# The experts' down products as one fp32 pass, tanh combine weights and respaced tail steps in a transformer block on eight cores

## The diff under test

The down weights are loaded as plain fp32 (`w_down`) and are no longer split; the hidden activations aren't split either, so the ScalarE and GpSimd steps called `hidden` go, and a down product is one fp32 matmul instead of three fp32r passes. `LAG` goes from 10 to 8 and the hidden ring from 16 to 32 buffers. The weighing of the first half's units moves from VectorE to GpSimd; that of the second half stays on VectorE. The combine weights are formed with two tanh on ScalarE in place of exponentials (one of which was a power on GpSimd). The tail's VectorE steps are cut shorter, and the table is spaced anew.

```diff
     GP = 3
     GC = DH + 1
     NM = NE * NF
-    LAG = 10
-    NA = 8
+    LAG = 8
     NGU = 4
-    FIRST_WEIGHED = (3, 5)
+    FIRST_WEIGHED = (4, 7)
     WPARTS = 2
...
-        w_hi = fb("w_hi", [P, NE, 3 * FF], F32R)
-        w_lo = fb("w_lo", [P, NE, 3 * FF], F32R)
-        w_raw = fb("w_raw", [P, 2, 3 * FF])
+        w_hi = fb("w_hi", [P, NE, 2 * FF], F32R)
+        w_lo = fb("w_lo", [P, NE, 2 * FF], F32R)
+        w_raw = fb("w_raw", [P, 2, 2 * FF])
+        w_down = fb("w_down", [P, NE, FF])
         t512 = fb("t512", [P, NT, D])
         xf = fb("xf", [P, NT, D])
...
-        NH = 16
+        NH = 32
         hid = fb("hid", [P, NH, HT])
...
+        th = fb("th", [P, 3, TPH * (E + 1)])
         comb = fb("comb", [P, TPH, E])
         combT = fb("combT", [TPH * E, P])
         h2_hi = fb("h2_hi", [P, T], F32R)
         h2_lo = fb("h2_lo", [P, T], F32R)
-        act_hi = fb("act_hi", [P, NA, HT], F32R)
-        act_lo = fb("act_lo", [P, NA, HT], F32R)
         dT = fb("dT", [P, T])
@@ -385,12 +384,12 @@
 
 
 
-        TAIL = (("context_rows", 1, 3), ("output_projection", 6, 4), ("residual", 6, 4), ("rms", 7, 6),
-                ("rms_root", 7, 6), ("rms_scale", 9, 7), ("h2_rows", 13, 8), ("h2_rest", 14, 10),
-                ("logits", 15, 10), ("best_logit", 15, 11), ("logits_exp", 15, 11), ("find_first", 17, 11),
-                ("find_second", 20, 11), ("difference", 22, 12), ("difference_exp", 23, 12),
-                ("block_residual", 24, 24), ("shares", 24, 13), ("combine", 25, 14),
-                ("combine_rows", 29, 17), ("combine_out", 30, 17))
+        TAIL = (("context_rows", 1, 4), ("output_projection", 3, 5), ("residual", 4, 5), ("rms", 5, 6),
+                ("rms_root", 7, 6), ("rms_scale", 9, 7), ("h2_rows", 10, 10), ("h2_rest", 12, 12),
+                ("logits", 12, 11), ("best_logit", 13, 11), ("find_first", 14, 11), ("second_logit", 15, 12),
+                ("logits_tanh", 17, 12), ("find_second", 16, 12), ("second_place", 17, 13), ("halves", 18, 13),
+                ("exponents", 19, 15), ("difference", 20, 15), ("difference_tanh", 22, 19),
+                ("block_residual", 21, 26), ("combine", 23, 19), ("combine_rows", 24, 21), ("combine_out", 25, 21))
         LAST_SLOT = max(at for _, at, _ in TAIL)
         FIRST_TAIL = (NP + 2) * NU + 4
@@ -444,9 +443,6 @@
                         if weighed % NM >= NF:
                             steps.append(("weigh", weighed, 0))
                         weighed += 1
-                while hidden < min(u - 1, max(weighed - (u < 2 * NM), NF)):
-                    steps.append(("hidden", hidden, 0))
-                    hidden += 1
                 if u >= LAG:
                     steps.append(("down", u - LAG, 0))
...
             sp.wait_ge(s_oT, 1)
             for e in range(2):
-                sp.dma_start(w_raw[:, e, :], w_experts[:, e, :]).then_inc(s_we[e], 16)
+                sp.dma_start(w_raw[:, e, :], w_experts[:, e, 0:2 * FF]).then_inc(s_we[e], 16)
...
                 sp.wait_ge(s_wlo, WPARTS * (e - 1))
-                sp.dma_start(w_raw[:, e % 2, :], w_experts[:, e, :]).then_inc(s_we[e % 2], 16)
+                sp.dma_start(w_raw[:, e % 2, :], w_experts[:, e, 0:2 * FF]).then_inc(s_we[e % 2], 16)
+                if e == 2:
+                    sp.dma_start(w_down[:, :, :], w_experts[:, :, 2 * FF:3 * FF]).then_inc(s_wd, 16)
...
+                piece = slice(i * 2 * FF // WPARTS, (i + 1) * 2 * FF // WPARTS)
                 pool.tensor_tensor(w_lo[:, e, piece], w_raw[:, e % 2, piece], w_hi[:, e, piece], ALU.subtract).then_inc(s_wlo, 1)
 
-            def hidden_low(u):
-
-                pool.wait_ge(s_ahi, u + 1)
-                pool.tensor_tensor(act_lo[:, u % NA, :], hid[:, u % NH, :], act_hi[:, u % NA, :], ALU.subtract).then_inc(s_alo, 1)
+            def weigh(u):
+                h, e = u // NM, u % NM // NF - 1
+                if u % NF == 0 and e % (E // 4) == 0:
+                    pool.wait_ge(s_cld[h][e // (E // 4)], 16 * (E // 4))
+                pool.wait_ge(s_prod, u + 1)
+                pool.tensor_tensor(hid[:, u % NH, :], hid[:, u % NH, :], cb[h][:, e].rearrange("p t n -> p (t n)"), ALU.mult).then_inc(s_wtd[h], 1)
 
             for kind, a, b in order:
                 if kind == "split":
@@ -707,17 +706,14 @@
...
                 elif kind == "block_residual":
 
                     mine = slice(a * TPH, (a + 1) * TPH)
                     pool.wait_ge(s_x3, (a + 1) * TPH)
...
-                elif kind == "hidden":
-                    hidden_low(a)
+                elif kind == "weigh" and a < NM:
+                    weigh(a)
 
         @block.scalar
         def _(act):
...
-            def hidden_high(u):
-                if u % NM < NF:
-
-                    act.wait_ge(s_prod, u + 1)
-                else:
-                    act.wait_ge(s_wtd, u + 1 - (u // NM + 1) * NF)
-                if u >= NA:
-
-                    act.wait_ge(s_dn, u - NA + 1)
-                act.activation(act_hi[:, u % NA, :], hid[:, u % NH, :], ACT.Copy).then_inc(s_ahi, 1)
-
             for kind, a, b in order:
                 if kind == "place_q":
...
                     h2_rows_out(a)
-                elif kind == "logits_exp":
+                elif kind == "logits_tanh":
                     act.wait_ge(s_lgm, a + 1)
-                    act.activation(rt[:, 1], rt[:, 0], ACT.Exp).then_inc(s_lge, 1)
-                elif kind == "difference_exp" and a == 0:
-                    act.wait_ge(s_dd, 1)
-                    act.activation(r1[:, 5, :], r1[:, 4, :], ACT.Exp).then_inc(s_de, 1)
+                    act.activation(th[:, 0], lg_less[:, :], ACT.Tanh, scale=0.5).then_inc(s_lge, 1)
+                elif kind == "difference_tanh":
+                    act.wait_ge(s_dd, a + 1)
+                    act.activation(r1[:, 5, :], r1[:, 4, :], ACT.Tanh, scale=0.5).then_inc(s_de, 1)
                 elif kind == "silu":
                     silu(a)
-                elif kind == "hidden":
-                    hidden_high(a)
                 elif kind == "down_out":
                     act.wait_ge(s_dn, (a + 1) * NM)
@@ -1170,52 +1153,53 @@
             def wide(i):
                 return r1[:, i, :].unsqueeze(2).broadcast_to([P, TPH, E])
 
+            def first_of(pick):
+                link(dve.tensor_reduce(r1[:, 1, :], pick, AX, ALU.max))
+                link(dve.tensor_tensor(pick, pick, wide(1), ALU.is_equal))
+
             def best_logit(h):
                 u = ("logits", h, 0)
                 dve.wait_ge(s_ring, place_of[u] + 1)
                 lg = ring_bank(u)[:, 0:TPH * E].rearrange("p (t e) -> p t e", t=TPH)
                 link(dve.tensor_reduce(r1[:, 1, :], lg, AX, ALU.max))
-                link(dve.tensor_tensor(rt[:, 0], lg, wide(1), ALU.subtract))
+                link(dve.tensor_tensor(less, lg, wide(1), ALU.subtract))
                 dve.sem_inc(s_rel_dve, 1)
+
+            def find_first():
+                link(dve.scalar_tensor_tensor(rt[:, 2], less, 0.0, rank[:, :, :], ALU.is_ge, ALU.mult))
+                first_of(rt[:, 2])
+
+            def second_logit():
+                link(dve.scalar_tensor_tensor(rt[:, 3], rt[:, 2], -3e38, less, ALU.mult, ALU.add))
+                link(dve.tensor_reduce(second, rt[:, 3], AX, ALU.max))
                 dve.sem_inc(s_lgm, 1)
 
-
-            def first_of(pick):
-                link(dve.tensor_reduce(r1[:, 1, :], pick, AX, ALU.max))
-                link(dve.tensor_tensor(pick, pick, wide(1), ALU.is_equal))
-
-            def find_first():
-                link(dve.scalar_tensor_tensor(rt[:, 2], rt[:, 0], 0.0, rank[:, :, :], ALU.is_ge, ALU.mult))
-                first_of(rt[:, 2])
-
             def find_second():
-
-                link(dve.scalar_tensor_tensor(rt[:, 3], rt[:, 2], -3e38, rt[:, 0], ALU.mult, ALU.add))
-                link(dve.tensor_reduce(r1[:, 3, :], rt[:, 3], AX, ALU.max))
-                link(dve.tensor_tensor(rt[:, 4], rt[:, 3], wide(3), ALU.is_equal))
+                link(dve.tensor_tensor(rt[:, 4], rt[:, 3], second.unsqueeze(2).broadcast_to([P, TPH, E]), ALU.is_equal))
                 link(dve.tensor_tensor(rt[:, 4], rt[:, 4], rank[:, :, :], ALU.mult))
-                first_of(rt[:, 4])
-
-            def difference(h):
+
+            def halves():
+                link(dve.tensor_tensor(rt[:, 0], rt[:, 2], rt[:, 4], ALU.add))
+                link(dve.tensor_tensor(rt[:, 1], rt[:, 4], rt[:, 2], ALU.subtract))
+                link(dve.tensor_scalar(rt[:, 0], rt[:, 0], 0.5, None, ALU.mult))
+
+            def exponents(h):
 
                 dve.wait_ge(s_lge, h + 1)
-                link(dve.tensor_reduce(r1[:, 2, :], rt[:, 1], AX, ALU.add))
+                link(dve.tensor_scalar(th[:, 1], th[:, 0], -1.0, 1.0, ALU.mult, ALU.add))
+                link(dve.reciprocal(th[:, 1], th[:, 1]))
+                link(dve.scalar_tensor_tensor(th[:, 2], th[:, 0], 1.0, th[:, 1], ALU.add, ALU.mult))
+
```

(71 more changed lines are left out.)

## The program it belongs to

```python
h2 = rmsnorm(X, norm2_w).reshape(B * S, d)
logits = h2 @ router_w
probs = jax.nn.softmax(logits, axis=-1)
topw, topi = jax.lax.top_k(probs, TOP_K)
topw = jax.nn.softmax(topw, axis=-1)
combine = jnp.sum(jax.nn.one_hot(topi, N_EXPERTS, dtype=h2.dtype) * topw[..., None], axis=1)
shared = swiglu(h2, sh_gate, sh_up, sh_down)
gate = jnp.einsum('td,edf->etf', h2, e_gate)
up = jnp.einsum('td,edf->etf', h2, e_up)
eout = jnp.einsum('etf,efd->etd', jax.nn.silu(gate) * up, e_down)
spec = jnp.einsum('etd,te->td', eout, combine)
moe_out = (shared + spec).reshape(B, S, d)
return X + moe_out
```

## The kernel as it stood

| what | us |
|---|---|
| time, median of 3 runs (240.45 to 241.65) | 241.4 |
| the profiled execution's own time | 239.71 |
| its span, first to last instruction, slowest core | 238.0 |
| TensorE busy (share of the span) | 195.8 (82%) |
| VectorE busy | 170.6 (72%) |
| ScalarE busy | 109.7 (46%) |
| GpSimd busy | 139.1 (58%) |

### Profiler output for the unedited kernel

How to read it: one execution, slowest core, us unless ns; L and a number is a source line. 1 busy time by engine, 2 the same in 40 slices (tenths; PEclk the granted TensorE clock), 3 DMA queues, 4 the chain that set the end, 5 groups by cost and what they waited for, 6 DMA issues and landing times.

```text
span 238.0 us, 3761 instructions; the slowest of 8 cores (234.8 to 238.0 us)
## 1 busy us (share of the span) xinstructions
PE 195.8 (82%) x1269; PEld 126.9 (53%) x1269; DVE 170.6 (72%) x373; ACT 109.7 (46%) x216; POOL 139.1 (58%) x224
## 2 busy tenths in 40 slices
PE   7796159999999786978788888898888849599993
PEld 7545013434589685924223333343336849499992
DVE  3565899999699863053876787787885576977990
ACT  2227210100211036152647878788689467465760
POOL 2160599595799991030037757758585364466992
PEclk9889555999999997597997999999999988979997
DMA  5200000000000000220590122211220600005001
GB/s 120 82 0 0 1 0 3 0 1 0 0 0 3 0 0 0 53 83 13 163 155 9 60 66 69 66 34 44 61 67 9 172 0 0 0 17 165 3 0 44
DMA packets 9826, 9.32 MB, mean 39 GB/s; under 512 B 1312, under 2 KB 8240, under 8 KB 9808
## 3 DMA queue, kind: packets, MB, share of 16 engines
q1 hardware_dynamic: 9520, 8.69, 13.7%
q10 hardware_dynamic: 288, 0.39, 0.9%
HBM read 7.82 MB, written 1.26 MB: 38 GB/s over the span
## 4 chain that ended last, share of the span: by engine, by line
DVE 40%; PE 34%; POOL 8%; issue 6%; DMA 5%; ACT 5%; DVEq 0%; POOLq 0%; ACTq 0%; SPq 0%
DVE negm L1135 10%; POOL act_lo L698 6%; DVE sh L1057 4%; DVE sprod L1055 4%; PE psum L1353 3%; PE psum L1494 3%; DMA wmod_sb<-wmod 3%; PE psum L1313 3%; PE psum L1534 2%; DMA cb_first<-combine_rows 2%; DVE tb L1038 2%; DVE lm L1029 2%; PE psum L1563 2%; DVE tmp L1028 2%; ACT tb L786 2%
## 5 line engine op out<-in xcount | busy, mean ns | idle before, releaser
L1135 DVE TENSOR_REDUCE negm<-psum 128x1 f32<-128x512 f32 x64 | 40.9, 685 | 11.3 <-PE psum L1494 9.9
L698 POOL TENSOR_TENSOR act_lo<-hid,act_hi 128x256 fp32r<-128x256 f32 x36 | 28.6, 817 | 16.4 <-ACT act_hi L892 16.4
L843 ACT ACTIVATE ex<-psum 128x1024 f32<-128x1024 f32 x32 | 31.8, 1020 | 4.2 <-PE psum L1519 4.0
L1534 PE MATMUL psum<-ex,v_ext 128*32 128x256 f32 x256 | 21.3, 406 | 2.6 <-ACT ex L843 2.5
L1494 PE MATMUL psum<-ks,qs 64*128 64x512 bf16 x64 | 22.6, 394 | 0.7 <-DVE ks L1126 0.4
L1563 PE MATMUL psum<-h_hi,w_hi 128*128 128x256 f32 x72 | 21.7, 301 | 0.4 <-DVE hid L1237 0.4
L1237 DVE TENSOR_TENSOR hid<-psum,ex 128x256 f32<-128x256 f32 x36 | 14.9, 417 | 8.6 <-ACT ex L881 8.3
L1564 PE MATMUL psum<-h_hi,w_lo 128*128 128x256 f32 x72 | 21.0, 292 | 0.0
L1565 PE MATMUL psum<-h_lo,w_hi 128*128 128x256 f32 x72 | 21.0, 292 | 0.0
L892 ACT ACTIVATE act_hi<-hid 128x256 fp32r<-128x256 f32 x36 | 15.0, 416 | 13.1 <-DVE hid L1244 10.8
L1346 PE MATMUL psum<-amp,ident 128*128 128x512 f32 x16 | 11.6, 880 | 9.5 <-POOL amp L624 9.5
(11 more groups left out here) (258 smaller groups left out, 458.8 us busy)
## 6 DMA issues: line engine op xcount, KB each, us to landing
w_raw<-w_experts SPq DMA_DIRECT2D x9, 384.0 KB, 3.4
cb_first<-combine_rows SPq DMA_DIRECT2D x8, 128.0 KB, 3.6
ex<-combine_rows SPq DMA_DIRECT2D x8, 128.0 KB, 3.2
score_rows<-parts SPq DMA_DIRECT2D x2, 240.0 KB, 2.6
qs<-score_rows SPq DMA_DIRECT2D x2, 240.0 KB, 4.7
ks<-score_rows SPq DMA_DIRECT2D x2, 240.0 KB, 6.3
wmod_sb<-wmod ACTq DMA_DIRECT2D x1, 384.0 KB, 6.2
score_rows<-parts SPq DMA_DIRECT2D x2, 160.0 KB, 2.1
```

Source lines behind the costliest of these rows:

```text
L698: pool.tensor_tensor(act_lo[:, u % NA, :], hid[:, u % NH, :], act_hi[:, u % NA, :], ALU.subtract).then_inc(s_alo, 1)
L843: act.activation(ex[:, n % NX], psum[:, 3 + 2 * (n % 2):5 + 2 * (n % 2), :], ACT.Exp, scale=SCALE).then_inc(s_ex, 1)
L1135: dve.tensor_reduce(negm[:, w % 2, i // 2, i % 2:i % 2 + 1], ring_bank(u), AX, ALU.max, negate=True).then_inc(s_rel_dve, 1)
L1534: last = pe.matmul(bank(7)[at:at + 32, 0:HT], v_ext[:, 2 * j + i, 2 * p + g, :], ex[:, n % NX, g, half_of(i)], start=first, stop=final, ti ...
```

## Timing with the edit

Faster: a run takes 1.0% less time than it did.

The changed kernel takes 238.56 us (median of 4 runs, 237.78 to 238.84), the kernel before 241.27 us in the same comparison. The ratio is 0.9895 with a 95% interval of 0.9851 to 0.9938. It is faster by 2.7 us, where 6 us were forecast.

What follows compares the result with a forecast made beforehand. Expert units bound by TensorE only part of the time, with two gaps and GpSimd's remainders at the end. 182 + 41.5 + 3 + 2 gives 228.5 against 234 us; with 0.5 us from attention, 6 us off: 235.4 us, range 231.5 to 238.8.

Steps and rivals of the forecast that it cites:

- 6 us were forecast: Whole kernel: 5.5 us off the span up to the last down product, plus 0.5 us from the attention windows.
- several slots sooner: First half's tail: its combine weights were to come several slots sooner, listed among the gains with no separate size.
- 0.5 us gained in the attention windows: Attention windows: splitting a third fewer weights relieves ScalarE and GpSimd, put at 0.5 us.
- the first expert unit at 182 us: Start of the expert units: about 182 us, the base to which their work and leftover idle were added.
- The rival that was named: Expert units: GpSimd's weighings wait for the load, both gaps stay, longer down products add 3.5 us; about 243.5 us; slower 0.05.
- Down product: Expert units: fp32 product about 0.45 us against 0.35 us for three fp32r passes, 3.5 us more over 36 units.
- Gaps: TensorE near idle 190 to 195 us, half idle 205 to 210 us; much of both to go, 2 us idle left.
- The weighing's move to GpSimd: First half's expert units: GpSimd waits for the combine weights' load in place of VectorE, whose wait goes.
- The wait that it was to remove: First gap: VectorE waits 4.7 us for the first half's combine weights, with the second half's tail behind it.

## Looking back

### Why the prediction was only half right

**Main cause.** The span is cut at the first and last row maximum that VectorE takes in the attention windows, the first gate product of the expert units and the last down product; times are medians over the cores. The change gained 8.2 us in the expert units and lost 5.2 us ahead of them, so 3.0 us were left by stages and 2.7 us in the kernel's time (241.27 to 238.56 us). The loss comes from the new slots of the first half's tail. They put 12 more small VectorE instructions between the row maxima of the last attention windows. The stage of the row maxima grew from 56.2 to 60.0 us; with the old slots put back alone it was 56.4 us, and the kernel before with the new slots alone took 59.0 us for it. On core 3, 2.4 us of the growth fall among the last five maxima, where these 12 steps stand, and 1.8 us ahead of them, with the other tail steps that moved. The stage from the last maximum to the first gate product grew from 6.7 to 8.1 us. On that core TensorE had waited 1.36 and 0.52 us for VectorE, then its granted clock fell to 0.50 (1.2 GHz), and a wait of 2.04 us for the last maxima followed at half clock. With matmuls of no use in the first and the last of these waits the clock stayed at 1.00, this stage took 5.7 us and the kernel 235.29 us, while the row maxima still took 60.0 us. So the clock explains all of the growth behind the last maximum and none of the 3.8 us ahead of it.

**The step that failed** is the credit given to the first half's tail: combine weights "several slots sooner" counted as free, 0.5 us gained in the attention windows, the first expert unit at 182 us. On the slowest core it started at 188.0 us, against 180.8 us before. Of these 7.2 us the row maxima account for 4.3 us and the stage behind them for 1.4 us; 1.5 us had come up ahead of the first maximum, where the cores of one run differ by more than that. The trace of the kernel before had shown what was needed. VectorE was already busy for 7.6 to 8.7 us of each 10 us in these windows (third engine of each row):

```profile
150.00:160.00 10.00, 8.98 (x89) 3.87 (x90) 7.66 (x14) 8.12 (x13) 6.94 (x17) 1.00 0.20 47
...
170.00:175.00 5.00, 4.11 (x47) 1.36 (x43) 4.54 (x13) 3.83 (x6) 2.99 (x8) 1.00 0.08 15
175.00:180.00 5.00, 3.90 (x50) 1.62 (x50) 4.19 (x15) 4.14 (x8) 4.67 (x9) 1.00 0.20 66
```

And the router's steps from the second choice on lay behind the last maximum, where nothing waited for VectorE's maxima any more; a slot number of 20 or more meant just that. Moving a step from slot 20 to 16 puts it between the maxima.

The range held the time (231.5 to 238.8 us), close to its upper end. The rival that was named, gaps in the expert units that stay, did not come about; the loss that did come was not named.

**Down product, right.** An fp32 product was put at 0.45 us against 0.35 us for three fp32r passes; it took 0.43 us (the last eight in 3.47 us). It costs TensorE more and still pays. With the down product changed alone the kernel took 236.09 us, and its expert units 48.3 us instead of 52.8: the rounding on ScalarE and the remainders on GpSimd, thirteen of which had set the pace for 11.3 us near the end, are gone. That one part brings at least as much as the whole change.

**Gaps, right in size, wrong in part on the reason.** The expert units were forecast at 46.5 us (182 to 228.5) and took 44.6 us; 36 units at 0.70 and 0.43 us are 40.7 us of them, so they are now close to TensorE's own work. The spacing did this, with the later start of the second half's weighing: with both put back alone the units took 50.2 us and the kernel 245.11 us. The weighing's move to GpSimd, which the forecast counted among the things that free VectorE, did nothing: with it undone the kernel took 238.59 us and the units 44.6 us. The wait that it was to remove had been read as 4.7 us. That was the length of the load; VectorE stood still for 2.05 us of it, and took products of other units meanwhile:

```profile
188.05 0.43 DVE L1244 TENSOR_TENSOR hid<-hid,cb_first 128x256 f32<-128x256 f32 x1 [2.05 <-DMA cb_first<-combine_rows]
```

In the full change the combine weights of the first half are transposed 4.4 us ahead of the first gate product, where the kernel before did it just then; that may be why it no longer matters which engine waits for them, but no run undid both. With the first half's old slots in the changed kernel, where the transpose stands at the first gate product again, the units took 45.8 us, so the earlier weights are worth no more than 1.2 us in them.

**The first half's spacing has a reason of its own.** With its old slots the changed kernel took 237.07 us and not the 234 to 236.5 us expected. All the router steps from the second choice on then follow the last maximum, ScalarE's second tanh waited 3.02 us for them ahead of the last exponentials, TensorE waited 2.81 us behind those, and the clock fell as well: 9.5 us to the first gate product. In the kernel before, ScalarE waited 0.86 us at this place. Neither placing is good: one holds the maxima, the other the exponentials.

### What to carry to other kernels

Before small steps are spread over more slots, look at which engine ends each slot. A step of 0.2 us is nearly free behind the last wait for that engine, unless another engine's order hangs on it, as the second tanh did here. In front of that wait it holds the others up: with 12 more such steps between the maxima, and others moved ahead, that stage grew by 3.8 us. Time a change stage by stage between fixed events, since a gain of 8.2 us and a loss of 5.2 us looked like one small gain. A wait that TensorE enters just ahead of a dense stage can cost more than its length, since here the matmuls behind it ran at half clock for 7 to 10 us; fill it, or move it to where little follows.

### What the runs showed of the hardware

On every core of the changed kernel a stretch of 7 to 10 us at 0.50 of the clock stands ahead of the expert units, and eight matmuls that take 0.64 us took 1.08 us. On seven cores the clock fell after TensorE had waited 1.36 or 1.37 us and then up to 0.52 us, and its wait for the last maxima (1.16 to 2.05 us) came after the fall; on the eighth the clock fell during that wait, there 2.48 us. The kernel before waited up to 0.65 us at a time in the same windows on core 3 and stayed at 1.00. Seven fp32 matmuls of no use in the waits, three in the first and four in the last one, kept the clock at 1.00 there on all cores and made the whole kernel 3.3 us shorter by the medians (238.56 to 235.29 us), 3.0 us by the two ratios to the kernel before. The Trainium skill's page "TensorE: Matmul & The Clock Gate", section "HAM oscillation — how this bites in real kernels", describes a kernel that loses its clock in waits of 3 to 5 us between groups of matmuls. These traces show the same loss, but after waits of no more than 1.37 us on seven of the eight cores.

The same VectorE instruction on 16 elements a partition took 0.17 us in some places and 0.68 us in others. On the changed kernel's timeline of GpSimd, beside the two long ones:

```profile
175.96 0.72 POOL L690 TENSOR_TENSOR w_lo<-w_raw,w_hi 128x256 fp32r<-128x256 f32 x1
...
177.56 0.73 POOL L713 TENSOR_TENSOR t<-x,rows 128x256 f32<-128x256 f32 x1
```

VectorE's step at 176.04 us (0.68 us) ends with the first and the one at 177.67 us (0.65 us) with the second; both read two tensors. At 0.17 us each they would have saved about 1.0 us of the 3.76 us that the 12 steps take (an estimate from these durations). The Trainium skill's "GPSIMD Engine Reference", section "1. Specifications", says that GpSimd shares its SBUF interfaces with VectorE and names VectorE's instructions in a 2-port mode or with two SBUF inputs as the ones that collide; these two have two inputs, and the trace agrees.

The kernel before loaded a ScalarE table twice in the expert units, for one exponential between silus:

```profile
199.28 1.28 ACT L915 ACT_TABLE_LOAD   x1
...
201.12 1.28 ACT L881 ACT_TABLE_LOAD   x1
```

The changed kernel has no load there: its tanh ran between exponentials in the attention windows and between silus in the expert units without one. The Trainium skill's "ScalarE: Activation LUTs", section "Table sets: the hidden batching unit", lists tanh in the set of exp, and for the attention windows the trace agrees.
